# Asking for the x rows of a graph layer's node stage on ScalarE's queue, with two groups normalised ahead of the last message step

**Profile.** The page is one execution under the profiler, slowest core; times in us unless marked ns, Lnnn a source line. Parts: engine busy times, 40 slices in busy tenths (PEclk is TensorE's granted clock), DMA queues, the critical chain, the costliest instruction groups (busy, mean ns, idle before and its releaser), DMA issues. The chain is left out here.

```text
span 1200.6 us, 31067 instructions
## 1 busy us (share of the span) xinstructions
PE 1111.7 (93%) x5388; PEld 691.7 (58%) x5388; DVE 1067.3 (89%) x4391; ACT 942.9 (79%) x3334; POOL 813.5 (68%) x1387
## 2 busy tenths in 40 slices
PE   0399999999999999999999999999769999999997
PEld 0364444444444444444444444444369999999997
DVE  1439999999999999999999999999769999999995
ACT  0149888888888888888888888888558778787885
POOL 4028888887888888788888788888235555555553
PEclk9999999999999999999999999999969999999999
DMA  1102222122222221221222212212189999999994
GB/s 44 32 10 69 70 68 67 58 70 66 66 61 70 68 66 59 68 68 60 67 68 68 67 60 68 68 59 69 53 232 297 293 291 293 289 290 293 294 290 123
DMA packets 88271, 143.30 MB, mean 119 GB/s; under 512 B 17683, under 2 KB 56916, under 8 KB 88244
## 3 DMA queue, kind: packets, MB, share of 16 engines
q0 software_dynamic: 28224, 76.93, 21.6%
q1 hardware_dynamic: 60020, 66.07, 18.3%
HBM read 91.44 MB, written 51.49 MB: 119 GB/s over the span
## 5 line engine op out<-in xcount | busy, mean ns | idle before, releaser
L620 PE MATMUL y_ps<-w_all,hT 128*128 128x512 f32 x1568 | 728.7, 601 | 13.8 <-DVE sum_a L739 3.9
L620 PEld LDWEIGHTS y_ps<-w_all,hT 128*128 128x128 f32 x1568 | 275.8, 191 | 358.7 <-issue 207.3
L417 POOL DMA_INDIRECT xg<-x,idx x392 | 381.0, 972 | 138.8 <-ACT h L536 80.3
L507 ACT ACTIVATE z<-y_ps,mix 128x128 f32<-128x128 f32 x784 | 245.3, 364 | 90.2 <-PE y_ps L620 86.5
L739 DVE SCALAR_TENSOR_TENSOR sum_b<-y_ps,mix,sum_b 128x128 f32<-128x128 f32 x784 | 266.4, 340 | 0.0
L392 POOL TENSOR_TENSOR u<-z 128x128 f32<-128x128 f32 x392 | 182.6, 466 | 47.3 <-ACT z L507 42.4
L456 POOL DMA_DIRECT2D out<-res x98 | 75.8, 774 | 139.7 <-DVE res L975 131.5
L587 ACT ACTIVATE hw<-xw,shift,nrstd 128x128 f32<-128x128 f32 x392 | 161.4, 482 | 8.5 <-DVE shift L966 5.7
L739 DVE SCALAR_TENSOR_TENSOR sum_a<-y_ps,mix,u 128x128 f32<-128x128 f32 x392 | 134.9, 344 | 26.1 <-POOL u L392 26.1
L674 PE MATMUL y_ps<-w_loop,hwT 128*128 128x128 f32 x782 | 152.5, 276 | 0.0
L675 PE MATMUL y_ps<-seg,pick 96*128 96x128 f32 x782 | 152.3, 276 | 0.0
(11 more groups left out here) (97 smaller groups left out, 1328.5 us busy)
## 6 DMA issues: line engine op xcount, KB each, us to landing
seg<-msgs SPq DMA_DIRECT2D x391, 96.8 KB, 3.5
msgs<-msg SPq DMA_DIRECT2D x98, 258.0 KB
xw<-x POOLq DMA_DIRECT2D x97, 256.0 KB, 4.9
out<-res POOLq DMA_DIRECT2D x97, 256.0 KB, 4.1
xg<-x,idx POOLq DMA_INDIRECT x392, 2.5
w_all<-L_gnn_weight SPq DMA_DIRECT2D x1, 512.0 KB, 5.4
src_all<-src SPq DMA_DIRECT2D x1, 194.5 KB
dst_i<-dst SPq DMA_DIRECT2D x1, 194.5 KB
```

What stands on the lines that cost most here:

```text
L417: nc.gpsimd.indirect_dma_start(xg[:, q, j, :], None, x, bass.IndirectOffsetOnAxis(ap=idx[:, q, j:j + 1], axis=0)).then_inc(s_gather[q * G ...
L507: ins = nc.scalar.activation(z[:, r, b, :], y_ps[r][:, b, :], ACT.Copy, scale=mix[:, q, j, b:b + 1])
L620: nc.tensor.matmul(y_ps[r][:, b0:b0 + B // 2, :], hT[:, q, j, :], w_all[:, b0:b0 + B // 2, :], start=True, stop=True).then_inc(done, 1)
```

**Starting point.**

| | value |
|---|---|
| time, median of 3 | 1199.86 us |
| span of the profiled execution | 1200.6 us |
| busy in the whole span: PE, DVE, ACT, POOL | 93%, 89%, 79%, 68% |
| last product of the message stage ends | 864.2 us |
| last message (DVE L772) ends, its store is issued | 866.62 us, 866.78 us |
| products after TensorE's stop of 2.44 us ahead of 847.24 us | 8 in 5.14 us |
| products from 855.49 us on | 16 in 7.03 us |
| granted TensorE clock, 840 to 860, 870 to 880, 880 to 890, 900 to 920 us | 0.91, 0.50, 0.67, 1.00 |
| DMA share and GB/s, 870 to 880 / 880 to 890 / 940 to 1180 us | 0.76, 209 / 0.96, 254 / 0.98, 289 |
| node stage, per instruction: relu L587, stats L935, pick L944, results L975 | 482, 277, 1202, 692 ns |

**Reference program.**

```python
h = jnp.maximum(_layernorm(x, axis=-1), 0.0)
W_rel = jnp.einsum('rb,bdf->rdf', w_comp, weight)            # (32, 128, 128)
agg = segment_sum(h[src] * norm, etype * n_nodes + dst)      # (32, 50000, 128)
node_repr = jnp.einsum('rnd,rdf->nf', agg, W_rel) + h_bias + h @ loop_weight
return x + jax.nn.relu(node_repr)                            # float32
```

**Modification.** ScalarE's queue asks for all x rows: the first eight groups ahead of step NG-1, group g+5 in step g of the node stage. ScalarE and VectorE normalise groups 0 and 1 ahead of step NG-1 (group 1 up to its square root on ScalarE). GpSimd keeps the stores of the results and `rel`. On VectorE the same functions stand higher up in the file, and nothing in them is changed.

```diff
-            def load_x(g, n, q, full=G, last=0):
+            def finish_and_prepare(g, n, q):
                 if not is_before(g, LRING):
                     store_results(g - LRING, q)
-                if full:
-                    pool.dma_start(xw[:, q, 0:full, :], X_WIN[:, bass.ds(g * G, full), :]).then_inc(n_x[q], 16)
-                if last:
-                    pool.dma_start(xw[0:last, q, full, :], x[(NW - 1) * P:N, :]).then_inc(n_x[q], 16)
                 if not is_before(g, LAG):
                     relative(g - LAG, round_before(n, q, LAG, LRING), (q - LAG) % LRING)
...
-            sweep(pool, NGW - 1, load_x, LRING, LRING)
+            sweep(pool, NGW, finish_and_prepare, LRING, LRING)
             last_g = NGW - 1
-            load_x(last_g, last_g // LRING, last_g % LRING, LAST_FULL, LAST)
...
-            sweep(act, NG - 1, step)
-            step(NG - 1, (NG - 1) // RING, (NG - 1) % RING)
-            for j in range(G):
-                scale_bases(NG - 1, (NG - 1) % RING, j)
...
+            def load_x(g, q, full=G, last=0):
+                if not is_before(g, LRING):
+                    act.wait_ge(n_res, g - (LRING - 1))
+                    hold(act, passed["act"])
+                if full:
+                    act.dma_start(xw[:, q, 0:full, :], X_WIN[:, bass.ds(g * G, full), :]).then_inc(n_x[q], 16)
+                if last:
+                    act.dma_start(xw[0:last, q, full, :], x[(NW - 1) * P:N, :]).then_inc(n_x[q], 16)
+
+            X_LEAD = 5
+
+            def node_step(g, n, q, ahead=True):
+                if not is_before(g, LRING - X_LEAD) and not beyond(g, NGW - 1 - X_LEAD):
+                    load_x(g + X_LEAD, (q + X_LEAD) % LRING)
+                window_relu(g, q)
+                if ahead:
+                    window_std(g + 1, q + 1)
+                window_hT(g, q)
+
+            sweep(act, NG - 1, step)
+            for g in range(LRING):
+                load_x(g, g)
             window_std(0, 0)
-            sweep(act, NGW - 1, node_step, LRING, LRING)
-            node_step(NGW - 1, (NGW - 1) // LRING, (NGW - 1) % LRING, False)
+            window_relu(0, 0)
+            window_std(1, 1)
+            step(NG - 1, (NG - 1) // RING, (NG - 1) % RING)
+            for j in range(G):
+                scale_bases(NG - 1, (NG - 1) % RING, j)
+
+            window_hT(0, 0)
+            sweep(act, NGW - 1 - X_LEAD, node_step, LRING, LRING, 1)
+            load_x(NGW - 1, (NGW - 1) % LRING, LAST_FULL, LAST)
+            for g in range(NGW - 1 - X_LEAD, NGW):
+                node_step(g, g // LRING, g % LRING, g < NGW - 1)
...
+            for g in range(2):
+                window_stats(g, 0, g, range(G))
+                window_means(g, g)
+                window_rstd(g, g)
+                window_shift(g, g)
+
             step(NG - 1, (NG - 1) // RING, (NG - 1) % RING)
             step(NG, NG // RING, NG % RING)
...
-            for g in range(2):
-                window_stats(g, 0, g, range(G))
-                window_means(g, g)
-                window_rstd(g, g)
-                window_shift(g, g)
             for g in range(2):
                 window_rows(g, g)
```

More of the change, by code:

```diff
@@ L211, in build_layer @@
         s_iotas = sem("s_iotas")
-        passed = {e: sem(f"passed_{e}") for e in ("sp", "pool", "dve")}
+        passed = {e: sem(f"passed_{e}") for e in ("sp", "pool", "dve", "act")}
         s_padded = sem("s_padded")
@@ L579, in window_std, with window_relu @@
                 nc.scalar.activation(nstd[:, r, :], nmv[:, r, :, 1], ACT.Sqrt, bias=eps_col[:, 0:1]).then_inc(n_std, 1)
-            def node_step(g, n, q, ahead=True):
+            def window_relu(g, q):
                 r = q % NRING
@@ L589, in node_step, with window_hT @@
                 ins.then_inc(n_h, 1)
-                if ahead:
-                    window_std(g + 1, q + 1)
+            def window_hT(g, q):
+                r = q % NRING
                 act.wait_ge(n_hT, g + 1)
@@ L882, in _, with window_stats, window_rows, window_means @@
                                            in1=start_c[:, :], op0=ALU.mult, op1=ALU.add).then_inc(s_start, 1)
+            def window_stats(g, n, q, tiles, x_loads=1):
+                r = q % NRING
+                if 0 in tiles:
+                    dve.wait_ge(n_x[q], n * 16 + 16 * x_loads)
+                for j in tiles:
+                    nc.vector.bn_stats(nstats[:, r, j, :], xw[:, q, j, :]).then_inc(n_bn, 1)
+            def window_rows(g, q, windows=G):
+                r = q % NRING
+                if not is_before(g, NRING):
+                    dve.wait_ge(n_y, g - (NRING - 1))
+                shape = [SEG_P, windows * CHUNKS, P]
+                dve.wait_ge(n_rel, g + 1)
+                nc.vector.tensor_tensor(
+                    pick[0:SEG_P, r, 0:windows, :, :].rearrange("p j c n -> p (j c) n"),
+                    iota_n[0:SEG_P, :].unsqueeze(1).to_broadcast(shape),
+                    rel[:, r, 0:windows, :].rearrange("p j c -> p (j c)").unsqueeze(2).to_broadcast(shape),
+                    ALU.is_equal).then_inc(n_pick, 1)
+            def window_means(g, q):
+                r = q % NRING
+                dve.wait_ge(n_bn, g * G + G)
+                hold(dve, passed["dve"])
+                for j in range(G):
+                    ins = nc.vector.bn_aggr(nmv[:, r, j, :], nstats[:, r, j, :])
+                ins.then_inc(n_mv, 1)
+            def window_rstd(g, q):
+                r = q % NRING
+                dve.wait_ge(n_std, g + 1)
+                nc.vector.reciprocal(nrstd[:, r, :], nstd[:, r, :]).then_inc(n_rstd, 1)
+            def window_shift(g, q):
+                r = q % NRING
+                dve.wait_ge(n_rstd, g + 1)
+                nc.vector.scalar_tensor_tensor(out=shift[:, r, :], in0=nmv[:, r, :, 0], scalar=-1.0,
+                                               in1=nrstd[:, r, :], op0=ALU.mult, op1=ALU.mult).then_inc(n_shift, 1)
+            for g in range(2):
[3 more added lines that the diff above has]
+                window_shift(g, g)
             step(NG - 1, (NG - 1) // RING, (NG - 1) % RING)
@@ L927, in _ @@
                     nc.vector.tensor_tensor(ccur[:, 0:F], ccur[:, 0:F], mix_ps[:, 0:F], ALU.add).then_inc(c_new, 1)
[L930 to L967, removed]
             def results(g, n, q, windows=G):
```

**Effect.** Run time went up by 1.1%.

The changed kernel takes 1212.97 us (median of four runs, 1212.83 to 1213.71), beside 1199.59 us for the kernel before on the same chip. The ratio is 1.011 (95% interval 1.0095 to 1.0124): 13.4 us slower. The forecast was 1201.5 us with a range of 1196.5 to 1206, so the time lies outside the range.

What follows compares the result with a forecast made beforehand. TensorE was taken to bound the node stage; 1199.9 us plus 5 for the late last message minus 3 back gave 1201.9, less a little for better overlap: 1201.5 us, with an 8 in 10 range of 1196.5 to 1206 us.

Steps and rivals of the forecast that it cites:

- The steady node stage: Node stage, 940 to 1180 us: not shortened, as TensorE bounds it; one ScalarE issue fits in about 0.6 us a group.
- The cost of the late message step: At the last message step, which starts 4.1 us late: the last message is delayed by 5 us (3 to 7).
- What comes back: Last message store about 1 us sooner, third group's seg about 2 us sooner: 3 us back (1 to 5).
- the prediction's two terms: Where the two stages meet: 5 us lost by the last message's delay, 3 us back from earlier store and seg loads.
- The end of the range: In the node stage: an issue on ScalarE costs more than its slack, which gives the top, 1206 us.

**Why the prediction was wrong.**

**The steady node stage was said to be unchanged, and it holds the whole loss.** The prediction said that one x load issued in each group should fit into ScalarE's 47.6 us of idle time, 0.6 us a group. It didn't. The main cause of the 13.4 us is that ScalarE issues the x load ahead of the relus of the same group, and that this issue has to wait for VectorE's results of three groups earlier, whose buffer it fills. Those results end only just then: 69 of the 90 issues start 0.10 to 0.26 us behind them. The relus stand behind the wait and the issue of 0.38 us, and start 0.73 us after the results instead of 0.37 us. The results in turn wait for products that TensorE can run only behind the transposes of an earlier relu, so the delay goes round, and a group takes 3.31 instead of 3.155 us: 14 us over 90 groups. With the same issue moved behind the four relus of its step, and nothing else altered, the kernel takes 1198.56 us instead of 1212.97. That run shows that the place of the issue is the cause; that the wait for the results, and not the 0.38 us alone, makes it late is read from the trace, and no run took the wait away by itself.

**What failed was the reading of idle time as slack.** Most of ScalarE's 0.6 us a group is the time in which it waits for TensorE to transpose what it has just produced, or for VectorE's means beside that. It can be used only by work that stands there. Ahead of the relus there was almost no idle time: 7.9 us in a stretch of 280 us, and the relu followed the copy at once. TensorE busy for 239.69 of 240 us was read correctly as the bound, but it didn't say how near the second bound was.

By the Trainium skill's page "DMA: Bandwidth & Descriptors" (section "Issuing engines are not separate DMA queues"), the time on the sequencer to initiate a DMA is usually small relative to the DMA. This trace agrees: 0.38 us of issue beside a median of 3.8 us to landing. What costs here is that small part with the wait ahead of it, 90 times.

**The cost of the late message step was far too high.** The prediction said that the last message would come 5 us late (3 to 7), since ScalarE and VectorE first normalise two groups. It came 1.5 us late. ScalarE began the step 6.7 us after the end of its work ahead of it, instead of 4.0 us, so 2.7 us late instead of the 4.1 forecast. It had issued the first x at 844.34 us, 1.4 us before its last calculation ahead of it ended, and VectorE found x there when it came at 848.49 us. Of these 2.7 us 1.2 were caught up, as TensorE had run ahead by two tiles (the prediction had three) and ScalarE worked them off without waiting for it. TensorE then stopped for 1.0 us and not for 3, and its clock did not fall again: the next products ran 20 in 8.75 us.

**What comes back was right in cause and nearly in size.** Forecast: 1 us from the store of the last messages and 2 us from the message loads `seg`, since x is out of the DMA queues by then. Measured: the first `seg` is asked for 4.62 instead of 5.09 us after the last message, and the third group's offsets (`rel`) follow 8.25 instead of 11.25 us after that: 0.5 and 3.0 us, 3.5 in all. With x early and the normalisation left behind the messages the third `rel` came sooner still, so the normalisation has no part in it.

**Net at the seam of the two stages,** the prediction's two terms made 2 us slower. With the x loads of groups 8 and later back on GpSimd the kernel takes 1199.21 us beside 1200.45, ratio 0.9992 (0.9982 to 1.0001): some 1 us faster, or nothing.

**The end of the range** named an issue that costs more than ScalarE's slack, with 1206 us. The mechanism was named, its size wasn't worked out, and that the issue waits for results was left out. A bound could have been taken from the trace before: there the relu starts 0.37 us after the results that such an issue has to wait for, and two small table stores on SyncE's queue take 0.34 and 0.24 us to issue. An excess of 0.1 us in 90 groups is already 9 us.

**What to carry to other kernels.**

Before giving an engine one more instruction in a loop, follow the rings of dependences through it (here relu, transposes and products, results, issue, next relu) and ask at which place the engine waits for what it has itself set going; an instruction is free there and can cost most of its time elsewhere, whatever the engine's idle total says. Count the wait that the instruction brings with it too: all that stands behind it on its engine waits as well. Here a DMA issue that has to wait for a buffer was free behind a block of queued calculation, and cost 14 us between a copy and the calculation that others needed. If a change moves two things, such as the seam and the steady loop here, price the loop first: 0.155 us in each of 90 groups outweighed every microsecond at the seam.

**What the runs showed of the hardware.**

- An issue on ScalarE's queue overlaps calculations that stand ahead of it. Behind four relus (1.65 us) it started 0.23 us after the first relu had; behind a copy of 0.60 us it started 0.08 us after the copy's start where its buffer was free, and later where it had to wait for VectorE's results. The Trainium skill's page "Advanced Engine Details and Errata" (section "Sequencer and Instruction Queues") says that the sequencer pushes an engine instruction into a queue and reads the next; the runs agree.
- A calculation behind an issue did not overlap it: in each of the 90 groups of the changed kernel the relu started after the issue had ended, 0.05 to 0.39 us behind it and 0.10 in the median.
- A 256 KB x load takes 0.37 to 0.45 us to issue in the loop from ScalarE and 0.39 us from SyncE. Eight in a row from ScalarE ran at some 0.5 to 0.7 us each (844.34 to 849.54 us).
- GpSimd's `rel` took 562 ns in the median after the change and 217 ns before. It now runs while VectorE builds `pick`; whether that makes it longer was not tested. With the issue behind the relus it was as long, and the kernel was not slower than before, so it cost nothing here.
- Through ScalarE's hardware queue x went in 51,584 packets for 25.6 MB, and the whole kernel has 132,015 packets instead of 88,271 for the same 143.3 MB. With the issue behind the relus, x on the same queue, the DMA engines still moved 287 GB/s beside 289 before, and the time was no longer than before.
